# First attention of a four-layer kernel: scores made by rows and transposed, compact projections, projections between the tiles

## The diff under test

The weights come compact (256 columns each for queries, keys and values). A batch's keys and queries are projected once and split into a high and a low part. Products with 0/1 matrices ("picks", units RK and RQ) then copy these parts, three to a head, into the 128 rows of a pair of heads. Scores are made twice. By rows they serve only for the maxima of four heads (a "quad"), which are joined, transposed (unit M), negated and written by DMA as row 49 of the queries. Transposed, with keys on the partitions, they come out less their maximum, and ScalarE's exponential gives the weights as by-values needs them. The sums come from a column of ones in the values, spread by a product with a 0/1 matrix (unit B), and GpSimd scales the heads after by-values. All is unrolled over 192 slots. Row scores run 20 slots ahead, by-values five behind, and the side units of the next batch (C, V, RK, RQ) stand between the tiles, after the first batch with one PSUM bank.

```diff
+QUADS = B * H0 // 4
+T_END = 12 * QUADS
+S_AHEAD, AV_LAG = 20, 5
+FIRST_SLOT, LAST_SLOT = -40, T_END + 10
+def side_units():
+    out = []
+    for b in range(B):
+        at = 48 * (b - 1)
+        out += [(at + 9 + k, "C", b, k) for k in range(4)]
+        out += [(at + 21 + k, "V", b, k) for k in range(3)]
+        for g in range(HP0):
+            slot = at + 13 + 12 * (g // 2) + 4 * (g % 2)
+            out += [(slot, "RK", b, g), (slot + 2, "RQ", b, g)]
+    for q in range(QUADS):
+        out += [(12 * q - 6, "M", q, 0), (12 * q + 20, "B", q, 0)]
+    return sorted(out)
+SIDE = side_units()
+SIDE_AT = {x[0]: k for k, x in enumerate(SIDE)}
+PLACE = {x[1:]: k for k, x in enumerate(SIDE)}
+N_EARLY = sum(x[0] < -8 for x in SIDE)
+BY_ACT = ("RK", "V", "M")
+DONE = []
+for _x in SIDE:
+    _who = "act" if _x[1] in BY_ACT else "dve"
+    DONE.append((_who, 1 + sum(w == _who for w, _ in DONE)))
...
+def max_rows(q):
+    sp.wait_ge(p_side_act, DONE[PLACE["M", q, 0]][1])
+    m = q % 4
+    for h in range(2):
+        at = RS0 * h + MAX_ROW
+        sp.dma_start(QS[at:at + 1, h, 2 * m:2 * m + 2, :].bitcast(F32), MT[q % 2][4 * h:4 * h + 4, :].bitcast(F32)).then_inc(ld_max, 16)
...
-def scores(n):
-    h, qt = 4 * (n // 8) + n % 4, n % 8 // 4
-    if n >= 2:
-        pe.wait_ge(p_exp, b * TILES0 + n - 1)
-    for k in range(2):
-        lo, hi = (0, TC) if k == 0 else (TC, KEYS0)
-        last = mm(PS[:, 2 * (n % 2) + k, 0:hi - lo], QS[:, h // 2, h % 2, qt * P:(qt + 1) * P], KS[:, h // 2, lo:hi],
-                  start=True, stop=True)
-    last.then_inc(p_s, 1)
...
-for k in range(3):
-    kt = 3 * c + k
-    last = pe.transpose(PS[:, 4 + c, k * P:(k + 1) * P], P0[:, n % 4, kt * P:(kt + 1) * P], IDENT)
-last.then_inc(p_t, 1)
...
+def side(k):
+    _, kind, b, i = SIDE[k]
+    before = k - (4 if k < N_EARLY else 1)
+    if k == N_EARLY:
+        before = max(j for j in range(k) if j % 4 == 3)
+    if before >= 0:
+        who, count = DONE[before]
+        pe.wait_ge(side_done[who], count)
+    bank = PS[:, 4 + k % 4 if k < N_EARLY else 7, :]
+    if kind == "C":
+        ct, late = i // 2, i % 2
+        if i == 0:
             pe.wait_ge(ld_kw, 16)
+            pe.wait_ge(ld_h0, 32 * (b + 1))
+        if i == 1:
+            pe.wait_ge(ld_qw, 16)
+        cols = slice(TC, KEYS0) if late else slice(0, TC)
+        for c in range(CT):
+            ins = mm(bank[:, 0:T if late else TC], KW[:, c, ct * P:(ct + 1) * P], HTOK[:, c, cols], start=c == 0, stop=c == CT - 1)
+        if late:
+            for c in range(CT):
+                ins = mm(bank[:, T:2 * T], QW[:, c, ct * P:(ct + 1) * P], HTOK[:, c, cols], start=c == 0, stop=c == CT - 1)
+    elif kind == "V":
+        pe.wait_ge(ld_l0, 32)
+        for kt in (2 * i, 2 * i + 1):
+            for c in range(CT):
+                ins = mm(bank[:, (kt % 2) * E:(kt % 2 + 1) * E], HTOK[:, c, kt * P:(kt + 1) * P], VW[:, c, :],
+                         start=c == 0, stop=c == CT - 1)
+    elif kind == "RK":
+        ct, j = i // 4, i % 4
+        pe.wait_ge(side_done["dve"], DONE[PLACE["C", b, 2 * ct + 1]][1])
+        pe.wait_ge(p_pick, 1)
+        pe.wait_ge(p_mask, 1)
+        mm(bank, PICK_KH[:, j], KQ[0][:, ct, 0:TC], start=True, stop=False)
+        mm(bank, PICK_KL[:, j], KQ[1][:, ct, 0:TC], start=False, stop=False)
+        ins = mm(bank, MASK_ROWS_R, MASKB[:, b * TC:(b + 1) * TC], start=False, stop=True)
+    elif kind == "RQ":
+        ct, j = i // 4, i % 4
+        for at, cols, high, low in ((0, slice(TC, KEYS0), PICK_KH, PICK_KL), (T, slice(KEYS0, KEYS0 + T), PICK_QH, PICK_QL)):
+            mm(bank[:, at:at + T], high[:, j], KQ[0][:, ct, cols], start=True, stop=False)
+            ins = mm(bank[:, at:at + T], low[:, j], KQ[1][:, ct, cols], start=False, stop=True)
+    elif kind == "M":
+        pe.wait_ge(ld_const, N_CONST)
+        pe.wait_ge(p_mm, b + 1)
+        ins = pe.transpose(bank[0:8, 0:P], MXC[b % 2], IDENT)
+    else:
+        pe.wait_ge(p_ave, b + 1)
+        ins = mm(bank[:, 0:T], SUM0, AVE[b % 2], start=True, stop=True)
+    ins.then_inc(p_side, 1)
+def row_scores(n):
+    b, g, u = n // 24, n % 24 // 3, n % 3
+    if u == 0:
+        if n == 0:
+            pe.wait_ge(p_zero, 1)
+        for kind in ("RK", "RQ"):
+            who, count = DONE[PLACE[kind, b, g]]
+            pe.wait_ge(side_done[who], count)
+    if n >= 2:
+        pe.wait_ge(p_mx, n - 1)
+    for h in range(2):
+        bank = PS[:, 2 * (n % 2) + h, :]
+        if u < 2:
+            ins = mm(bank, QS[:, h, g, u * P:(u + 1) * P], KS[:, g, 0:TC], start=True, stop=True)
+        else:
+            for qt in range(2):
+                ins = mm(bank[:, qt * T:(qt + 1) * T], QS[:, h, g, qt * P:(qt + 1) * P], KS[:, g, TC:KEYS0], start=True, stop=True)
+    ins.then_inc(p_s, 1)
+def column_scores(t):
+    q, kt, r = t // 12, t % 12 // 2, t % 2
+    g = 2 * (q % 4) + r
+    if t % 12 == 0:
+        pe.wait_ge(ld_max, 32 * (q + 1))
+    if t == 0:
+        for who in ("act", "dve"):
+            pe.wait_ge(side_done[who], max(c for w, c in DONE[:N_EARLY] if w == who))
+    if t >= 2:
+        pe.wait_ge(p_exp, t - 1)
+    mm(PS[:, 4 + t % 2, :].rearrange("p (h n) -> p h n", h=2), KS[:, g, kt * P:(kt + 1) * P], QS[:, :, g, :],
+       start=True, stop=True).then_inc(p_st, 1)
+def by_values(c):
+    q, kt = c // 6, c % 6
+    b, m = q // 4, q % 4
+    if kt == 0:
+        if m == 0:
+            pe.wait_ge(side_done["act"], DONE[PLACE["V", b, 2]][1])
+        if q:
+            pe.wait_ge(p_ave, q)
+    pe.wait_ge(p_exp, 2 * c + 2)
+    for j in range(4):
+        head = 4 * m + j
+        ins = mm(PS[R0 * j:R0 * j + R0, 6, 0:T], VB[b % 2][:, kt, head * R0:(head + 1) * R0],
+                 PT0[c % 4][:, j // 2, (j % 2) * T:(j % 2 + 1) * T], start=kt == 0, stop=kt == KT0 - 1)
+    ins.then_inc(p_av, 1)
+for t in range(FIRST_SLOT, LAST_SLOT):
+    if 0 <= t < T_END:
+        column_scores(t)
+    n, odd = divmod(t + S_AHEAD, 2)
+    if not odd and 0 <= n < 24 * B:
+        row_scores(n)
+    c, odd = divmod(t - AV_LAG, 2)
+    if not odd and 0 <= c < 6 * QUADS and c % KT0:
+        for k in range(c - (c % KT0 == 1), c + 1):
+            by_values(k)
+    if t in SIDE_AT:
+        side(SIDE_AT[t])
...
+def low(k):
+    _, _, b, i = SIDE[k]
+    ct, late = i // 2, i % 2
+    dve.wait_ge(p_high, 4 * b + i + 1)
+    bank = PS[:, 4 + k % 4 if k < N_EARLY else 7, :]
+    parts = ((TC, 0, T, "k_b"), (KEYS0, T, T, "q_b")) if late else ((0, 0, TC, "k_b"),)
+    for to, at, n, bias in parts:
+        ins = dve.scalar_tensor_tensor(KQ[1][:, ct, to:to + n], bank[:, at:at + n], cv(bias, ct),
+                                       KQ[0][:, ct, to:to + n].bitcast(F32), ALU.add, ALU.subtract)
+    ins.then_inc(p_side_dve, 1)
+def latent_rows(k):
+    g = SIDE[k][3]
+    dve.wait_ge(p_side, k + 1)
...
+if u < 2:
+    dve.tensor_reduce(out[:, 0, :, r, u], banks, AX.X, ALU.max).then_inc(p_mx, 1)
+else:
+    dve.tensor_reduce(out[:, 1, :, r, :], banks.rearrange("p h (t n) -> p h t n", t=2), AX.X, ALU.max).then_inc(p_mx, 1)
+if n % 6 == 5:
+    dve.wait_ge(p_mx, n + 1)
+    if q >= 2:
+        dve.wait_ge(p_side, PLACE["M", q - 2, 0] + 1)
+    dve.tensor_tensor(MXC[q % 2], MX[q % 2][:, 0, :], MX[q % 2][:, 1, :], ALU.max).then_inc(p_mm, 1)
...
+dve.reciprocal(RCP[q % 2], PS[:, 7, 0:T]).then_inc(p_side_dve, 1)
...
+def side(k):
+    _, kind, b, i = SIDE[k]
+    act.wait_ge(p_side, k + 1)
+    bank = PS[:, 4 + k % 4 if k < N_EARLY else 7, :]
+    if kind == "C":
+        ct, late = i // 2, i % 2
+        parts = ((TC, 0, T, "k_b"), (KEYS0, T, T, "q_b")) if late else ((0, 0, TC, "k_b"),)
+        for to, at, n, bias in parts:
+            ins = A(KQ[0][:, ct, to:to + n], bank[:, at:at + n], ACT.Identity, bias=cv(bias, ct))
+        ins.then_inc(p_high, 1)
+    elif kind == "RK":
+        A(KS[:, i, 0:TC], bank, ACT.Identity, bias=cv("k_one")).then_inc(p_side_act, 1)
+    elif kind == "V":
+        if b == 0:
+            act.wait_ge(p_ones, 1)
+        A(VB[b % 2].rearrange("p k (h d) -> p k h d", h=H0)[:, 2 * i:2 * i + 2, :, 0:D0],
+          bank.rearrange("p (k h d) -> p k h d", k=2, h=H0), ACT.Copy).then_inc(p_side_act, 1)
+    elif kind == "M":
+        if b >= 2:
+            act.wait_ge(ld_max, 32 * (b - 1))
+        A(MT[b % 2], bank[0:8, 0:P], ACT.Copy, scale=-1.0).then_inc(p_side_act, 1)
+def exp(t):
+    c, r = divmod(t, 2)
+    act.wait_ge(p_st, t + 1)
+    if r == 0 and c >= 4:
+        act.wait_ge(p_av, c - 3)
+    A(PT0[c % 4][:, r, :], PS[:, 4 + t % 2, :], ACT.Exp, scale=1.0 / D0).then_inc(p_exp, 1)
+def values_out(q):
+    act.wait_ge(p_av, 6 * q + 6)
+    if q >= 2:
+        act.wait_ge(p_at, q - 1)
+    A(AVE[q % 2], PS[:, 6, 0:T], ACT.Copy).then_inc(p_ave, 1)
...
+for q in range(QUADS):
+    heads = AT[:, q % 4, (q // 4) * T:(q // 4 + 1) * T]
+    pool.wait_ge(p_side_dve, DONE[PLACE["B", q, 0]][1])
+    pool.tensor_tensor(heads, AVE[q % 2], RCP[q % 2], ALU.mult).then_inc(p_mul, 1)
```

(166 more changed lines are left out.)

133 lines of the change are left out of this document (27 added, 106 removed).

## The computation

```python
kv_in = concat([ctx, x], axis=1)                  # 768 keys per batch
q = x @ q_w + q_b                                 # 256 queries, 16 heads of 16
k, v = split(kv_in @ kv_w + kv_b)                 # 16 heads of 16
s = einsum("bqhd,bkhd->bhqk", q, k) / 16 + mask   # mask on the ctx keys
o = einsum("bhqk,bkhd->bqhd", softmax(s), v) @ out_w + out_b
```

## The kernel as it stood

| what | before |
|---|---|
| time, median of 3 | 2188.52 us (2183.76 to 2189.13) |
| profiled execution: span | 2177.4 us |
| TensorE busy | 1937.1 us (89%) |
| VectorE busy | 1458.0 us (67%) |
| ScalarE busy | 1019.3 us (47%) |
| GpSimd busy | 633.3 us (29%) |
| instructions | 35355 |

### Profiler output for the unedited kernel

One profiled execution on the slowest core, in us unless ns is written; L12 is line 12 of the kernel. 1 busy time (PEld: TensorE's weight loads), 2 busy tenths in 40 slices (PEclk: granted clock), 3 DMA queues, 4 the chain that ended last, 5 costly groups with the idle time before them and its releaser, 6 DMA issues.

```text
span 2177.4 us, 35355 instructions
## 1 busy us (share of the span) xinstructions
PE 1937.1 (89%) x11576; PEld 1511.0 (69%) x11576; DVE 1458.0 (67%) x3322; ACT 1019.3 (47%) x2198; POOL 633.3 (29%) x1134
## 2 busy tenths in 40 slices
PE   7888888887977797778999999998799999999969
PEld 4656565655435433547888898887688988888856
DVE  4848484822596459655887788887477888877850
ACT  3747474731301320144555555555355555555531
POOL 2515151500042004211334334332143343343220
PEclk9999999999997899878999999999799999999989
DMA  4000000012001100110000000000000000000010
GB/s 186 9 15 0 14 0 0 0 39 96 0 0 39 39 0 1 39 60 16 13 21 19 7 19 19 12 10 13 17 21 8 20 19 12 19 19 7 3 39 20
DMA packets 17950, 48.65 MB, mean 22 GB/s; under 512 B 2132, under 2 KB 8407, under 8 KB 15959
## 3 DMA queue, kind: packets, MB, share of 16 engines
q1 hardware_dynamic: 17880, 47.74, 6.6%
HBM read 46.68 MB, written 1.05 MB: 22 GB/s over the span
## 4 chain that ended last, share of the span: by engine, by line
PE 49%; DVE 5%; issue 3%; ACT 2%; POOL 0%; DVEq 0%; ACTq 0%
PE psum L778 38%; PE psum L815 4%; PE psum L488 1%; PE psum L480 1%; ACT arena L1446 1%; DVE a_probs_low L1220 1%; DVE small L1169 1%; PE psum L467 1%; PE psum L596 0%; PE psum L879 0%; PE psum L735 0%; DVE x_by_token L1194 0%; DVE arena L951 0%; PE psum L902 0%; PE psum L605 0%
## 5 line engine op out<-in xcount | busy, mean ns | idle before, releaser
L1541 POOL TENSOR_TENSOR arena<-arena,small 128x32 f32<-128x32 f32 x256 | 61.8, 241 | 701.9 <-DVE small L1181 701.9
L1446 ACT ACTIVATE arena<-psum,small 128x512 f32<-128x512 f32 x256 | 175.8, 687 | 131.6 <-DVE small L1175 129.3
L778 PE MATMUL psum<-a_probs_high,a_values_high 128*128 128x256 f32 x512 | 147.1, 287 | 36.3 <-issue 21.6
L1220 DVE TENSOR_TENSOR a_probs_low<-psum,a_probs_high 128x512 fp32r<-128x512 f32 x256 | 176.1, 688 | 1.6 <-ACT a_probs_high L1470 1.6
L1169 DVE TENSOR_REDUCE small<-psum 128x1 f32<-128x512 f32 x256 | 174.2, 680 | 3.7 <-PE psum L778 3.7
L1542 POOL TENSOR_SCALAR arena<-arena,small 128x480 f32<-128x480 f32 x256 | 171.8, 671 | 0.0
L1437 ACT ACTIVATE a_keys_high<-psum,arena 128x512 fp32r<-128x512 f32 x128 | 88.3, 690 | 161.2 <-PE psum L778 161.2
L815 PE MATMUL psum<-selections,arena 128*128 128x128 f32 x1024 | 154.7, 274 | 0.0
L1638 POOL TENSOR_TENSOR arena<-arena 128x1024 f32<-128x1024 f32 x32 | 70.0, 2188 | 286.9 <-DVE arena L1095 286.9
L1470 ACT ACTIVATE a_probs_high<-psum 128x512 fp32r<-128x512 f32 x256 | 151.9, 593 | 3.0 <-PE psum L815 1.5
L1340 ACT ACTIVATE arena<-psum,small 128x768 f32<-128x768 f32 x128 | 115.6, 903 | 65.3 <-DVE small L1003 65.0
(11 more groups left out here) (225 smaller groups left out, 5351.0 us busy)
## 6 DMA issues: line engine op xcount, KB each, us to landing
arena<-in_wp SPq DMA_DIRECT2D x32, 257.0 KB, 2.6
arena<-in_w SPq DMA_DIRECT2D x4, 1024.0 KB, 6.3
ctx_by_channel<-in_wqt SPq DMA_DIRECT2D x2, 2048.0 KB, 11.2
ctx_by_channel<-in_wof SPq DMA_DIRECT2D x2, 2048.0 KB, 8.4
arena<-in_wo SPq DMA_DIRECT2D x32, 128.0 KB, 2.0
arena<-in_wv SPq DMA_DIRECT2D x16, 256.0 KB, 2.7
rwkv_weights<-in_rw SPq DMA_DIRECT2D x1, 3040.0 KB, 20.5
arena<-in_rw SPq DMA_DIRECT2D x1, 3040.0 KB, 9.9
```

The source lines that it names most:

```text
L778: ins = mm(out, x[u], y[v], start=k == 0 and j == 0, stop=k == len(lhsTs) - 1 and j == len(PARTS) - 1)
L1220: dve.tensor_tensor(PT3[n // 2 % 2][1][:, :, cols], PS[:, T_BANKS[n % 2], :].rearrange("p (k n) -> p k n", k=KT3), PT3[n // 2 % 2][0][:, : ...
L1446: A(P3[:, n % 4, :], PS[:, n % 2, :], ACT.Exp, bias=small(1, n, p), scale=SCALE3, accum_out=small(2, n, p)).then_inc(a_exp, 1)
```

## On the chip

Faster: a run takes 4.8% less time than it did.

| what | before | after |
|---|---|---|
| time, median | 2186.14 us (4 runs) | 2080.62 us (4 runs) |
| ratio after to before | | 0.9518, 95% interval 0.949 to 0.9545 |
| profiled execution, span | 2177.4 us | 2077.4 us |
| TensorE busy | 1937.1 us | 1863.5 us |
| VectorE busy | 1458.0 us | 1383.1 us |

The kernel is 4.8% faster, 105.5 us by the medians. The range given was 2090 to 2175 us, the forecast 2130 us, so the gain is 1.8 times the forecast's. One of the four runs after took 3630.43 us, in a slow state, and is left out of the ratio; without it the median after is 2080.04 us.

A forecast was written before the change was run, and what follows sets the result against it. TensorE was taken as the nearest bound. 57 us less work and perhaps 25 us of idle time taken back, against 22 us charged, gave about 60 us less: 2130 us, range 2090 to 2175.

The forecast's parts named there:

- TensorE's work -57 us: First attention stage: about 202 us of TensorE products removed, about 145 us added, leaving 57 us less work.
- its idle time about -3 us: First attention stage: perhaps 25 us of TensorE's idle time taken back, 22 us charged for start, side bank and end.
- That TensorE is the nearest bound: In the changed stretch, about one batch of 110 us: TensorE busy 92.6 us, VectorE 70.7, ScalarE 65.3.
- Removed, about 202 us, and added, about 145 us: TensorE: weight transposes and repeated projections go; second scores 81 us, picks 57 and sums some 7 come.
- 57 us were put down: Pick products in 32 groups, three of 512 and four of 256 columns each, less the old mask products: 57 us.
- priced at 0.42 us: Each of 192 transposed score products of 512 columns costs TensorE 0.42 us, 81 us in all.
- Idle time, 25 us taken back: TensorE idled 17 us a batch, mostly behind maximum, exponential and normalisation; early maxima and filled projection gaps recover perhaps 25 us.
- 22 us charged for the start, the side bank and the end: Added 22 us: first batch's side units with little beside them, one side bank with ScalarE and VectorE in series, the end.
- The way to slower, a release across engines in each of 192 slots: Each slot waits 0.4 us or more, with products at the upper price: stage ten microseconds later, 2199 us; slower 0.09.

## Looking back

### Why the prediction was wrong: added products priced too high, and too little of the idle time taken back

The prediction had the direction right, and its sum of -60 us came from two terms: TensorE's work -57 us, and its idle time about -3 us (25 taken back, 22 charged). Measured in the stage: work -81.4 us (busy time 367.3 to 285.9), idle time -22 us (63.6 to 41.5), start -2.85 us. Both terms were too small, the work by 24 us and the idle time by 19 us.

**That TensorE is the nearest bound.** True in part. In the stage before it idled 63.6 of 430.9 us, 50.4 us of them waiting for the exponential that frees a score bank. Each bank went through maximum and exponential in series before it was free. With the maxima made over 256 of 768 keys, with no work of TensorE changed, the kernel before took 2160.4 us instead of 2180.7. So the old tiles hung on VectorE's maximum too. Taking TensorE's work out of them does not answer how much they hung on that work, for the granted clock fell with it. With two thirds of the 768 transposes taken out, the kernel before became slower, 2207.5 against 2181.8 us. In the tiles of one batch the granted clock was then 0.71 instead of 0.98, the same 48 records of products with the values took 2.79 us instead of 1.52, and TensorE was busy 54.7 us instead of 53.4. With the copies out of PSUM cut as well the kernel took 2166.4 us; the clock was 0.87 and TensorE's busy time in the whole stage 35.4 us less. What this work was worth at the old clock was not measured.

**Removed, about 202 us, and added, about 145 us.** The removed work was priced well, the added work too high. The table splits TensorE's busy time in the stage by kind, in us; each record counts from its start to the next record's start, or to its own end where that comes first, so that nothing counts twice.

| kind of product | before | after |
|---|---|---|
| transposes of the weights | 102.8 | |
| projections of queries and keys | 117.9 | 27.9 |
| picks and mask products | 13.5 | 54.1 |
| transposed scores | | 70.5 |
| sums, transposes of the maxima | | 6.4 |
| scores by rows | 64.3 | 51.6 |
| products with the values | 46.6 | 53.3 |
| projection of the values | 21.8 | 21.2 |

The first two rows are what was removed: 193 us against the 202 us priced. The next three are what was added: 117.5 us against 145. The picks cost 41 us more than the mask products did, where 57 us were put down, and the transposed scores 70.5 us where 81 us were. Two kinds that the prediction left alone moved as well: the scores by rows became 12.7 us cheaper with the same number of columns, which no run explains, and the products with the values 6.7 us dearer.

A transposed score product of 512 columns was priced at 0.42 us, between 0.32 us (a share of two score tiles) and 0.49 us (the busy time of a projection record of float32). It cost 0.37 us, nearer the lower. The price depends on what stands around a product. When each was made three times in a row, the middle one took 0.23 us from its start to the next. The query picks of 256 columns start 0.12 us apart where only products of their kind surround them. TensorE's timeline of after shows both (start, duration, what): the picks at 212.33 to 212.69, and a score product at 212.69, whose record shows 0.39 us while the next instruction starts 0.23 us later.

```profile
212.11 0.39 PE L597 MATMUL psum<-p_compact_high,p_pick 128*128 128x256 f32 x1
212.33 0.28 PE L598 MATMUL psum<-p_compact_low,p_pick 128*128 128x256 f32 x1
212.45 0.28 PE L597 MATMUL psum<-p_compact_high,p_pick 128*128 128x256 f32 x1
212.57 0.28 PE L598 MATMUL psum<-p_compact_low,p_pick 128*128 128x256 f32 x1
212.69 0.39 PE L637 MATMUL psum<-p_queries,p_keys 128*128 128x512 f32 x1
212.92 0.63 PE L621 MATMUL psum<-p_keys,p_queries 128*128 128x512 f32 x2
```

The Trainium skill's page "Perfetto Trace Analysis", section "Tensor Engine Instruction (MATMUL, LD_WEIGHTS)", says that the end of a matmul in a profile is estimated from its size and not observed; this trace agrees, with records that overlap the next start by 0.16 us. Busy times of groups overlap too, and don't add up: the group of the transposed scores shows 90.5 us where starts give 70.5. A price is read from starts, or from how the engine's busy time moves.

**Idle time, 25 us taken back.** This is the other step that failed. The wait of TensorE for the old exponential, 50.4 us in the trace of before, is 1.1 us after: all of it was taken back, not half. Now each score bank has one reader, the maximum or the exponential, and the maxima run twenty slots ahead; the two were not changed apart.

**22 us charged for the start, the side bank and the end.** Too low: the waits for the one PSUM bank through which the projections, picks and sums go are 35.4 us of the 41.5 us that TensorE still idles. That bank is emptied by ScalarE and VectorE in series for the compact projections, by three operations of VectorE for the query rows, and by a reciprocal of 1.75 us for the sums. So the net of idle time was -22 us, where the prediction had -3.

**The way to slower, a release across engines in each of 192 slots.** It did not occur: TensorE waited for the exponential of the new tiles only 1.1 us in total.

**The main cause of the 105.5 us.** It is two causes of about equal size. With the transposed score products made three times, TensorE is busy as long as before the change (363 against 367 us in the stage), and the kernel takes 2134.5 us against 2180.7 us before: 46 us (40 to 51) belong to the new form and order of the tiles, in which TensorE idles 18.9 us instead of 63.6. The other 54 us, from 2134.5 to 2080.6, came with TensorE's smaller work: 77 us less of it, of which 23 us came back as idle time (the two make 100 us, since the kernel before took 2180.7 us beside these runs and 2186.1 us beside the changed kernel's). The split holds for the new order. What the smaller work would have brought in the old order is not known, since the runs with fewer transposes had a lower clock.

**What did not bring it.** That the next batch's projections stand between the tiles: with the batches 96 slots apart, each batch's projections made after the last one's tiles with four PSUM banks, the kernel took 2080.3 us against 2080.6. There TensorE idled 35.2 us of the stage instead of 41.5, at a granted clock of 0.96 instead of 0.98. The Trainium skill's page "Perfetto Trace Analysis", section "Optimization Strategy", says that a kernel with several regimes may gain by interleaving them. No run here shows such a gain: TensorE's idle time is no smaller with interleaving through one bank, and interleaving with four was not tried.

**What stays open.** The 46 us of the order are not split between the maxima that run ahead, the transposed scores that do without scaling and copies ahead of by-values, and the longer distance to by-values. The 20 us of the short maxima bear on the first only. Why the granted clock fell with the transposes cut, and what the kernel would take without that fall, was not measured.

### What to carry to other kernels

Before TensorE's work is priced, ask what its banks wait for. Making the scores twice, each time for one reader, cost 70 us here, 0.37 us for 512 columns; it took the place of 103 us of transposes and went with the end of 50 us of waits. Price a product from start to start among the neighbours that it will have; a repeat behind itself is cheaper, 0.20 us here. Give removed work back to the new kernel: that splits a gain into less work and less waiting. Taking work from TensorE can lower its granted clock and so bring nothing; before such a run is read as proof that the work did not bind, compare the clock and the busy time over the same work, and not over the same microseconds.

### What the runs showed of the hardware

- The granted clock fell when TensorE was relieved in the old order. In one batch's tiles it was 0.98 in the kernel before, 0.71 with a third of the transposes, and 0.87 with shorter copies too; a mean between the levels of 2.4 and 1.2 GHz. The same 48 records of products with the values took 1.52 us before and up to 2.79 us with a third of the transposes. There TensorE's busy time in the whole stage was 371.7 us, more than the 367.3 us of before with 512 transposes more. The Trainium skill's page "TensorE: Matmul & The Clock Gate", section "Part 4: PE-mode transpose", says that transposes don't count as busy for the clock gate in the same way. By that rule taking them out would not have lowered the clock; here the clock fell, and the measurement decides for this case, though the gaps that they left may play a part.
- A product of 512 columns in fp32r kept TensorE 0.23 us from its start to the next record's when the same product stood before and behind it, and 0.37 us in the mean among the other products of the changed kernel, where most of its records showed 0.39 to 0.58 us.
- A reciprocal of 128x256 out of PSUM took 1749 ns on VectorE, where an addition of a column to 64x256 took 478 ns (L1086 in the trace of after). Sixteen of them are 28 us of VectorE, and two kinds of side unit waited for them, 7.1 us in all.
